# Regrouping the experts of a mixture layer, with wide token weights and a transposed router

## What was changed

The inner rows are regrouped: block j holds inner rows 2j and 2j+1 of all 64 experts. The turned token weights, already written twice ([64 + 64 rows, tokens]), are kept in SBUF as `cwx` and serve every block as they are; the spreading matmul is gone. The router takes its weights as the stationary operand and is turned afterwards. The top 8 are taken of the logits. The up passes rotate through four PSUM banks. The small loads are issued by ScalarE, the weight splits are on GpSimd and VectorE, and the `aux` items lie in other blocks.

```diff
-PROJ_BLOCK = (3, 6, 10, 13)
-V_BLOCK = (8, 11, 14, 15)
+PROJ_BLOCK = (1, 5, 9, 13)
+V_BLOCK = (3, 7, 11, 15)
...
-    for B in range(NBR, MIXED):
-        room = 1 if B < NBR + 6 else 2
+    for B in (NBR - 2, *range(NBR + 1, MIXED)):
+        room = 1 + (B > NBR and B % 2 == 0)
...
@@ TensorE
+            def route(c):
+                if c >= 2:
+                    pe.wait_ge(rt_ready, c - 1)
+                pe.wait_ge(x_split, c + 1)
+                dst, t = ps_h[0:E, c % 2, 0, :], slice(c * 512, (c + 1) * 512)
+                mm3(dst, rw_hi[:], rw_lo[:], x_hi[:, t], x_lo[:, t], stop=False)
+                mm(dst, rw_lo[:], x_lo[:, t], start=False, stop=True).then_inc(rt_done, 1)
...
-            for i in range(NT):
...
-                dst = ps_h[:, i // 8, 1, (i % 8) * E:(i % 8 + 1) * E]
-                t = slice(i * P, (i + 1) * P)
-                mm3(dst, x_hi[:, t], x_lo[:, t], rw_hi[:], rw_lo[:], stop=False)
-                last = mm(dst, x_lo[:, t], rw_lo[:], start=False, stop=True)
...
             def up(tc, j, n):
-                if not (isinstance(n, int) and n < 2):
-                    pe.wait_ge(sil_ready, n - 1)
+                if n >= 2:
+                    pe.wait_ge(sil_ready, n - 3 if n >= SHARED + 4 else min(n - 1, SHARED))
...
-                mm3(ps_h[:, j % 2, 0, :], w1_hi[:, c], w1_lo[:, c], x_hi[:, tok], x_lo[:, tok]).then_inc(h_ready, 1)
-                if j < NBR:
-                    if not (isinstance(n, int) and n < SHARED + 2):
-                        pe.wait_ge(hid_ready, n - (SHARED + 1))
-
-                    mm(ps_h[:, j % 2, 1, :], ex[:, j, :], cw[:, tok], start=True, stop=True).then_inc(c_ready, 1)
+                mm3(hidden(n), w1_hi[:, c], w1_lo[:, c], x_hi[:, tok], x_lo[:, tok]).then_inc(h_ready, 1)
...
@@ VectorE
+            dve.wait_ge(ld_w1, DMA)
+            dve.wait_ge(w1_split, 1)
+            V.tensor_copy(w1_hi[:, 0:SH], w1_sb[:]).then_inc(w1_high, 1)
+            dve.wait_ge(w1_high, 2)
+            V.tensor_tensor(w1_lo[:, 0:SH], w1_sb[:], w1_hi[:, 0:SH].bitcast(F32), ALU.subtract).then_inc(w1_split, 1)
...
             for c in range(4):
                 dve.wait_ge(cw_turned, c + 1)
                 t = slice(c * 512, (c + 1) * 512)
-                V.tensor_copy(cw[:, t], ps_h[:, c % 2, 1, :]).then_inc(cw_high, 1)
+                V.tensor_copy(cwx[:, t], ps_h[:, c % 2, 1, :]).then_inc(cw_ready, 1)
+            for c in range(4):
+                t = slice(c * 512, (c + 1) * 512)
+                dve.wait_ge(cw_ready, c + 1)
+                V.tensor_copy(cw[:, t], cwx[:, t]).then_inc(cw_high, 1)
                 dve.wait_ge(cw_high, c + 1)
-                V.tensor_tensor(cw[E:, t], ps_h[E:, c % 2, 1, :], cw[E:, t].bitcast(F32), ALU.subtract).then_inc(cw_ready, 1)
+                V.tensor_tensor(cw[E:, t], cwx[E:, t], cw[E:, t].bitcast(F32), ALU.subtract).then_inc(cw_split, 1)
...
             def weigh(j, n):
 
-                m = n - SHARED
+                t = slice((n - SHARED) // NBR * 512, ((n - SHARED) // NBR + 1) * 512)
                 dve.wait_ge(sil_ready, n + 1)
-                dve.wait_ge(c_ready, m + 1)
-                V.tensor_tensor(hid[:, j % 4, :], ps_h[:, j % 2, 1, :], hid[:, j % 4, :], ALU.mult).then_inc(hid_ready, 1)
+                V.tensor_tensor(hid[:, j % 4, :], cwx[:, t], hid[:, j % 4, :], ALU.mult).then_inc(hid_ready, 1)
...
@@ GpSimd
-            pool.wait_ge(mlp_high, 2)
-            G.tensor_tensor(w2_lo[:], w2_sb[:], w2_hi[:].bitcast(F32), ALU.subtract).then_inc(w2_split, 1)
+            def split(high, low, raw, high_done, count):
+                G.tensor_copy(high, raw).then_inc(high_done, 1)
+                pool.wait_ge(high_done, count)
+                return G.tensor_tensor(low, raw, high.bitcast(F32), ALU.subtract)
...
@@ host
-    w1 = _np.concatenate([i["ffn_w1"].transpose(1, 0, 2).reshape(D, -1), i["ffn_sw1"].transpose(1, 0, 2).reshape(D, -1)], axis=1)
+    w1 = _np.concatenate([i["ffn_w1"].transpose(1, 2, 0).reshape(D, -1), i["ffn_sw1"].transpose(1, 0, 2).reshape(D, -1)], axis=1)
```

More of the change, by code:

```diff
@@ L112 @@
 MIXED = 2 * NBR
-PROJ_BLOCK = (3, 6, 10, 13)
-V_BLOCK = (8, 11, 14, 15)
+PROJ_BLOCK = (1, 5, 9, 13)
+V_BLOCK = (3, 7, 11, 15)
+NEG = -3.0e38
+SH = NBR * P
 def pre_blocks():
@@ L138 @@
 MAX0_BLOCK = max(B for B in range(MIXED) if any(it[0] == "max" and it[1] == 0 for it in AT_BLOCK[B]))
-HEAD_DONE = len(head_items())
+HEAD_DONE = PRE.index(("v", NV - 1)) + 1
 RING = len([it for work in AT_BLOCK[:NBR + 9] for it in work])
-assert RING % 6 == 2
+RING -= (RING - 2) % 6
+ONE = len([it for work in AT_BLOCK[:8] for it in work])
+assert ONE % 2 == 0
 MOVED = [PRE.index(("proj", c)) + 1 for c in range(4)]
@@ L214, in program @@
         rest = sb("rest", [P, NT, E], F32, early)
+        rt_sb = sb("rt_sb", [E, N], F32, early)
         with ExitStack() as over:
+            w1s_sb = sb("w1s_sb", [P, HID - SH], F32, over)
+            w2s_sb = sb("w2s_sb", [P, HID - SH], F32, over)
             xn = sb("xn", [P, NT, D], F32, over)
-            w1_sb = sb("w1_sb", [P, HID], F32, over)
-            w2_sb = sb("w2_sb", [P, HID], F32, over)
-        wqkv_sb = sb("wqkv_sb", [P, 3, H * DH], F32, early)
+            w2_sb = sb("w2_sb", [P, SH], F32, over)
+            w1_sb = sb("w1_sb", [P, SH], F32, over)
         hid_hi = sb("hid_hi", [P, 4, 512], F32R, early)
         hid_lo = sb("hid_lo", [P, 4, 512], F32R, early)
+        wqkv_sb = sb("wqkv_sb", [P, 3, H * DH], F32, early)
         x_hi = sb("x_hi", [P, N], F32R, early)
@@ L246, in program @@
         sb2_sum = sb("sb2_sum", [P, 1], F32, early)
-        with ExitStack() as over:
-            ex_in = sb("ex_in", [P, NBR, P], F32, over)
         hid = sb("hid", [P, 4, 512], F32, early)
@@ L285, in program @@
         ld_four = sem("ld_four")
-        ld_eye, ld_small, ld_w1, ld_w2, ld_ex = sem("ld_eye"), sem("ld_small"), sem("ld_w1"), sem("ld_w2"), sem("ld_ex")
+        ld_eye, ld_small = sem("ld_eye"), sem("ld_small")
+        ld_w1s, ld_w2s, ld_w1, ld_w2 = sem("ld_w1s"), sem("ld_w2s"), sem("ld_w1"), sem("ld_w2")
         ld_pos, ld_wqkv = sem("ld_pos"), sem("ld_wqkv")
@@ L323, in aux_bank @@
         def aux_bank(k):
-            if k < 2:
+            if k < ONE:
                 return ps_a[:, 0, :]
@@ L329, in aux_before @@
         def aux_before(k):
-            if k < 4:
-                return (0, 1, 0, 2)[k]
+            if k < ONE + 2:
+                return k if k < ONE else (0, ONE)[k - ONE]
             if k < RING + 3:
@@ L346, in _ @@
                 sp.dma_start(gate[:, 4 * c:4 * c + 4, :], x_v[:, 4 * c:4 * c + 4, :]).then_inc(ld_x[c], DMA)
[L347 to L352, removed]
+            sp.dma_start(w1s_sb[:], w1[:, SH:]).then_inc(ld_w1s, DMA)
+            sp.dma_start(w2s_sb[:], w2[:, SH:]).then_inc(ld_w2s, DMA)
+            sp.dma_start(w2_sb[:], w2[:, 0:SH]).then_inc(ld_w2, DMA)
+            sp.dma_start(w1_sb[:], w1[:, 0:SH]).then_inc(ld_w1, DMA)
             for dst, src in ((cos_sb, cos), (sin_sb, sin), (bout_sb, b_out)):
@@ L355, in _ @@
             sp.dma_start(w_in[:], w_head[0]).then_inc(w_loaded, DMA)
-            sp.wait_ge(w1_split, 1)
+            sp.wait_ge(w1_split, 2)
+            sp.wait_ge(w2_split, 2)
             sp.dma_start(wqkv_sb[:], wqkv_all).then_inc(ld_wqkv, DMA)
@@ L454, in aux @@
                 dst = aux_bank(k)
-                if k in (2, RING):
-                    pe.wait_ge(gate_done, 2 if k == 2 else 3)
+                if k in (ONE, RING):
+                    pe.wait_ge(gate_done, 2 if k == ONE else 3)
                 if aux_before(k) > 0:
@@ L506, in _, with turn_logits @@
                 last.then_inc(xt_ready, 1)
+            def route(c):
[5 more added lines that the diff above has]
+                mm(dst, rw_lo[:], x_lo[:, t], start=False, stop=True).then_inc(rt_done, 1)
+            def turn_logits(c):
+                pe.wait_ge(rt_ready, c + 1)
+                for i in range(4 * c, 4 * c + 4):
+                    last = nc.tensor.transpose(ps_h[:, c // 2, 1, (i % 8) * E:(i % 8 + 1) * E], rt_sb[:, i * P:(i + 1) * P],
+                                               eye_sb[0:E, 0:E])
+                last.then_inc(logit_ready, 1)
@@ L508, in _ @@
             pe.wait_ge(rw_split, 1)
             pe.wait_ge(fenc_done, 4)
-            for i in range(NT):
-                if i % 4 == 0:
-                    pe.wait_ge(x_split, i // 4 + 1)
-                dst = ps_h[:, i // 8, 1, (i % 8) * E:(i % 8 + 1) * E]
-                t = slice(i * P, (i + 1) * P)
-                mm3(dst, x_hi[:, t], x_lo[:, t], rw_hi[:], rw_lo[:], stop=False)
-                last = mm(dst, x_lo[:, t], rw_lo[:], start=False, stop=True)
-            last.then_inc(logit_ready, 1)
+            route(0)
@@ L521, in up, with hidden @@
+            route(1)
+            turn_logits(0)
+            route(2)
+            turn_logits(1)
+            route(3)
+            turn_logits(2)
+            turn_logits(3)
+            def hidden(n):
```

(137 more changed lines are left out.)

41 lines of the change are left out of this document (14 added, 27 removed).

## What the kernel has to compute

```python
xn = layernorm(x)
probs = softmax(xn @ router_w + router_b)          # [2048, 64]
tw, ti = top_k(probs, 8); tw = tw / sum(tw)
for e in range(64):                                # W1[e]: 128 x 32, W2[e]: 32 x 128
    h = silu(xn @ W1[e] + B1[e]) @ W2[e] + B2[e]
    routed += (tw where ti == e)[:, None] * h
shared = sum over 2 experts of silu(xn @ SW1 + SB1) @ SW2 + SB2
x = x + attention(xn) * silu(routed + shared)
```

## Baseline

| | before |
|---|---|
| median of 3 runs | 1396.23 us (1394.26 to 1399.29) |
| profiled execution: its own time | 1395.65 us |
| its span | 1393.9 us |
| PE busy | 1340.3 us (96%) |
| DVE busy | 1191.8 us (86%) |
| ACT busy | 1198.9 us (86%) |
| POOL busy | 1148.2 us (82%) |

### Its profile

One profiled execution on the slowest core, in us unless ns is written; L12 is line 12 of the kernel. 1 busy time (PEld: TensorE's weight loads), 2 busy tenths in 40 slices (PEclk: granted clock), 3 DMA queues, 4 the chain that ended last, 5 costly groups with the idle time before them and its releaser, 6 DMA issues.

```text
span 1393.9 us, 42019 instructions
## 1 busy us (share of the span) xinstructions
PE 1340.3 (96%) x17459; PEld 886.7 (64%) x17459; DVE 1191.8 (86%) x2142; ACT 1198.9 (86%) x1910; POOL 1148.2 (82%) x1187
## 2 busy tenths in 40 slices
PE   7899899999999999999999999999999999999997
PEld 5687655666665666666666666666666666666665
DVE  6758779798989889998989898989898899989883
ACT  3776569899899989998899999998999899989986
POOL 3776659898898889897989798888988898979866
PEclk9999999999999999999999999999999999999998
DMA  7000202121121202020302021111212020202101
GB/s 260 1 1 19 52 12 50 32 48 35 34 51 26 56 17 68 17 65 11 74 10 69 6 53 32 47 35 30 54 25 58 17 67 17 65 10 72 33 2 32
DMA packets 38797, 57.91 MB, mean 42 GB/s; under 512 B 9232, under 2 KB 20912, under 8 KB 37808
## 3 DMA queue, kind: packets, MB, share of 16 engines
q1 hardware_dynamic: 38608, 55.24, 15.7%
HBM read 12.09 MB, written 1.05 MB: 9 GB/s over the span
## 4 chain that ended last, share of the span: by engine, by line
PE 58%; POOL 15%; ACT 12%; DVE 9%; issue 4%; DMA 1%; SPq 0%; POOLq 0%; ACTq 0%; DVEq 0%
PE ps_s L654 10%; PE ps_a L469 9%; PE ps_s L655 9%; POOL pl L1240 8%; PE ps_o L682 5%; PE ps_o L681 5%; PE ps_o L679 5%; ACT ph L832 5%; ACT pf L840 3%; ACT ps_s L843 3%; DVE max_p L985 2%; PE ps_a L492 2%; POOL turn L1220 2%; POOL swapped L1218 2%; POOL qk_lo L1212 2%
## 5 line engine op out<-in xcount | busy, mean ns | idle before, releaser
L1240 POOL TENSOR_TENSOR pl<-pf,ph 128x512 f16<-128x512 f32 x640 | 730.9, 1159 | 140.8 <-ACT pf L840 136.9
L985 DVE TENSOR_REDUCE max_p<-ps_a 128x1 f32<-128x512 f32 x1024 | 688.6, 682 | 94.1 <-PE ps_a L469 81.8
L832 ACT ACTIVATE ph<-ps_s 128x1024 f16<-128x1024 f32 x512 | 530.0, 1035 | 89.6 <-PE ps_s L655 84.9
L679 PE MATMUL ps_o<-v,ph 128*128 128x65 f16 x4096 | 447.8, 192 | 1.6 <-POOL pl L1240 1.5
L681 PE MATMUL ps_o<-v,ph 128*128 128x64 f16 x4096 | 448.3, 193 | 0.0
L682 PE MATMUL ps_o<-v,pl 128*128 128x65 f16 x4096 | 446.9, 192 | 0.0
L679 PEld LDWEIGHTS ps_o<-v,ph 128*128 128x128 f16 x4096 | 380.5, 96 | 67.6 <-POOL pl L1240 2.2
L681 PEld LDWEIGHTS ps_o<-v,ph 128*128 128x128 f16 x4096 | 376.3, 96 | 69.1 <-issue 0.6
L654 PE MATMUL ps_s<-qm,km 128*128 128x512 f16 x1024 | 388.6, 379 | 11.4 <-DVE pl L1122 8.7
L655 PE MATMUL ps_s<-qm,km 66*128 66x512 f16 x1024 | 390.5, 381 | 0.0
L469 PE MATMUL ps_a<-km,qm 128*128 128x512 f16 x1024 | 389.0, 380 | 1.3 <-DMA qm<-qk_lo 0.5
(11 more groups left out here) (165 smaller groups left out, 1466.0 us busy)
## 6 DMA issues: line engine op xcount, KB each, us to landing
swapped<-turn SPq DMA_DIRECT2D x256, 64.0 KB, 2.1
km<-qk_hi SPq DMA_DIRECT2D x32, 128.0 KB, 2.4
qm<-qk_hi SPq DMA_DIRECT2D x32, 128.0 KB, 2.4
qm<-qk_lo SPq DMA_DIRECT2D x32, 128.0 KB, 2.4
km<-qk_hi SPq DMA_DIRECT2D x64, 64.0 KB, 2.1
qm<-qk_hi SPq DMA_DIRECT2D x16, 256.0 KB, 3.5
km<-qk_lo SPq DMA_DIRECT2D x16, 256.0 KB, 4.1
w_sb<-w SPq DMA_DIRECT2D x2, 1280.0 KB, 7.1
```

The source lines that it names most:

```text
L679: mm(dst[:, 0:OW], ph[:, L % 4, c], v_sb[a][:, kt, 0:OW], start=(kt == 0 and qt == 0), stop=False, skip_group_check=True)
L832: nc.scalar.activation(ph[:, L % 4, :].rearrange("p (i q) -> p i q", i=2), ps_s[:, L % 2, :, :], ACT.Exp, scale=SCALE)\
L985: V.tensor_reduce(max_p[:, U % 2, qt, kc:kc + 1], src, AX.X, ALU.max).then_inc(aux_free, 1)
L1240: G.tensor_tensor(pl[:, L % 4, c], pf[:, n % PF, :], ph[:, L % 4, c], ALU.subtract).then_inc(pl_pool, 1)
```

## Timing with the edit

Slower: a run takes 0.73% more time than it did.

The changed kernel took 1405.55 us (median of 5 runs, 1405.32 to 1406.62) against 1396.23 us before. The ratio is 1.0073, with a 95% interval of 1.0062 to 1.0084: slower by 9.3 us. The profiled execution's span went from 1393.9 to 1404.7 us, 10.8 us more.

A forecast was written before the change was run, and what follows sets the result against it. It took the routed blocks to be bound by the weighting and GpSimd's low part excluding each other, no longer by TensorE. Terms 7 + 8 + 5 + 1 - 6 - 1.5, about 13 us more, gave 1409 us, range 1394 to 1426 us.

The forecast's parts named there:

- the exclusion: Routed blocks: VectorE's weighting, with both inputs from SBUF, and GpSimd's low part exclude each other; a block lasts 1.85 us.
- The saved matmul: Routed blocks: one TensorE matmul in seven goes, 1.64 to 1.40 us a block, 15 us at most over 64 blocks.
- A pure block costs 1.85 us: First 32 routed blocks: 1.29 + 0.69 us less some overlap, 0.21 us more each, about 7 us more.
- The mixed stage costs 8 us more: The 32 mixed blocks, where rotary additions want the same access: about 8 us more.
- The splits on VectorE: Shared stage: VectorE also splits w1 and token weights between SBUF operands against a busy GpSimd, about 5 us more.
- the cheaper turning: Token weights: turning them becomes cheaper, giving 1.5 us back.
- The shorter router: Router before the hidden stage: sixteen wide matmuls for 64 narrow ones, transposes, shorter reduction chain, saving about 6 us.
- Three more maximum tiles: Maximum tiles: three more are left for the end, costing 1 us.
- The way to the other side: Routed blocks: weighting overlaps low part, block 1.40 us, kernel near 1377 us; chance of faster by over 0.3% was 0.13.

## Looking back

### Why the prediction was right in its direction and size, and where it missed

The forecast was 1409 us (1394 to 1426), slower; measured were 1405.55 us against 1396.23 us before. The main cause was named beforehand and is shown: the weighting (the product of the hidden values with the token weights on VectorE) reads both inputs from SBUF, and in that form it and GpSimd's low part (the subtraction that splits the product for TensorE) run one after the other. With this one operand changed in the kernel before, and nothing else (the hidden values multiplied by themselves, so that the token weights are left out), the mixed stage, in which the last 32 weightings share the engines with the first pieces of the attention, grew from 68.5 to 74.7 us and the kernel took 1403.69 us. With the weights read from PSUM in the changed kernel, written there once for each chunk of 512 tokens, it took 1394.32 us, 11.2 us less than the changed kernel and a little less than the kernel before. In the trace of the changed kernel 6.4 us of the loss lie in the mixed stage and 5.4 us before the first weighting; the exclusion is shown as the cause of the 6.2 to 6.4 us, and of the loss of the 8.5 us that the dropped matmul is worth in the blocks before. For the 5.4 us see the splits and the router below.

Term by term:

- **The saved matmul is worth at most 15 us, and the exclusion turns it into slack.** Right. With the weights in PSUM the first 32 routed blocks (the pure ones, with no attention work between them) took 56.6 us with the spreading matmul put back in every block and 48.1 us without it, which is what the matmul is worth there; with the SBUF operand they took 56.6 us, as long as before. In the mixed stage the matmul was worth 1.1 us (69.2 against 68.1 us), so about 10 us in all.
- **A pure block costs 1.85 us, 7 us more for 32 blocks.** This term was mis-sized. The steady step was 1.70 us, and the stage took 56.6 us against 56.5 us, so the term was 0. The low part and the weighting last 1.29 and 0.69 us alone, 1.98 us together, so that some 0.28 us of start and end overlap where the forecast had allowed 0.13 us. It had also priced the old stage at 1.64 us a block, whereas the stage's other matmuls (gate and second bias) and the bound computations on VectorE had brought it to 56.5 / 32 = 1.77 us.
- **The mixed stage costs 8 us more.** It cost 6.4 us, and 6.2 us of that came with the operand alone. The rival was that the attention's first pieces now stand in other blocks, where TensorE waits 5.9 us for keys that a DMA moves and its granted clock falls (0.89 against 1.00); with the spreading matmul back, the weights read from PSUM and these pieces in their new places the stage took 69.2 us, so the places alone are worth less than 1 us here. With the operand changed in the kernel before, the clock was 0.98 and the stage still took 74.7 us.
- **The splits on VectorE cost 5 us and the cheaper turning gives 1.5 us back, net 3.5 us up to the first weighting.** Between the first silu and the first weighting it was 5.2 us: 2.9 us in the 16 shared blocks and 2.3 us behind them, where the splits of all four chunks of token weights stand. Which of the moved pieces of work costs the 2.9 us was not tested. Moving the four splits in among the weightings brought the first weighting from 70.7 to 66.1 us and lengthened the pure stage by 5.8 us; the kernel took 1409.42 us, no gain.
- **The shorter router saves 6 us.** This step failed: the first silu came 0.3 us later than before (39.3 us). From the first normalised tile to the first silu it took 17.6 us instead of 26.3 us, but the normalisation itself started 9.0 us later. The forecast read the router's instructions and not what the reordered small loads and the moved splits do ahead of them. VectorE waited for the small loads until 18.4 us, the last of which took 12.95 us to land. Moving that wait behind the normalisation gained nothing (1407.47 us), since GpSimd's weight splits then held the normalisation at 8.25 us instead of 4.19 us. With the wait moved and GpSimd's splits held back until the normalisation was done, the first silu came 3.3 us earlier and the kernel took 1403.20 us. The stretch from the first normalised tile to the first silu was then 22.2 us, so with an early start the stretch is only about 4 us shorter than before: the router's weights landed only at 19.0 us, and its wide matmuls came every 0.43 us, where most came every 0.23 us in the changed kernel. The 8.7 us are thus not the router's saving alone; they were measured behind a late start.
- **Three more maximum tiles for the end cost 1 us.** From the last weighting to VectorE's first low part of the attention it took 9.5 us instead of 10.2 us: nothing was lost.

The two largest misses, 7 us too many for the pure blocks and 6 us of a router gain that did not come, cancel. That is luck: the total was closer than its terms deserve. The way to the other side, a weighting that overlaps the low part after all, did not come; its end near 1377 us is also not what the forecast's own terms give, which is 1396.2 - 15 - 6 - 1.5 + 1, about 1375 us.

The Trainium skill, SBUF — State Buffer, section "SBUF: two separate sides", says that VectorE and GpSimd have one pair of ports in common, that an operation with two SBUF inputs takes it against a GpSimd operation that reads SBUF, and that the pair is "an exclusive lock, not a bandwidth split". The traces agree: in the kernel before, a VectorE operation on one column took 1.19 us and ended within 0.01 us of the GpSimd operation it had met. Where the page speaks of a lock for the whole instruction, the step of 1.70 us against 1.29 + 0.69 = 1.98 us shows that some 0.28 us of the two durations do overlap.

### What to carry to other kernels

Before an operand moves from PSUM to SBUF, look at what GpSimd does at that time: here an operation of VectorE that took 0.69 us beside a GpSimd operation of 1.29 us then made a step of 1.70 us for the pair, and this ate a whole matmul per block. A value that stays the same over many blocks can be kept in a PSUM bank instead, written once; here that took 11.2 us off. When an early stage is shortened, follow the chain of waits back to the first load: a wait that one edit removes may have hidden another, here of nearly the same length (the first silu moved by 0.9 us only).

### What the runs showed of the hardware

- Two engines that exclude each other both look busy throughout: in the changed kernel VectorE 20.0 and GpSimd 20.0 us of the 20 us from 80 to 100 us, with a median record of 1.75 us each. The sign is a median far over the minimum (0.67 and 1.26 us) in equal shapes, with no idle time before.
- The exclusion also holds small operations, and not only those with two tensor inputs: 16 columns took 1.12 us (two inputs) and 1.80 us (one) beside GpSimd's splits, and 0.17 us each once those were held back.
- In the changed kernel small loads on ScalarE's queue landed late while large ones were under way on another queue: the last, of 1 KB, took 12.9 us from issue to landing. That the large ones held it up was not tested.
- After TensorE's wait of 5.9 us for moved keys, fp32r matmuls of 512 columns came every 0.43 us, and from 167.55 us on every 0.23 us; the granted clock was 0.50 from 162.5 to 167.5 us, the lower of its two levels, 1.2 GHz. The granted clock does not always show this: in the kernel before, after an idle time of 4.26 us, such matmuls came every 0.43 us from 40.34 to 43.32 us at a granted clock of 1.00.
